# The gates' products of x made early and kept in DRAM, and a dense last chunk, in a recurrence with a mixture of experts

### What does this kernel compute?

```python
xW = einsum('ntd,dk->tnk', x, Wx) + b          # N = 32, T = 128, D = 128, 4 gates
a = xW[t] + h @ Wh                              # one step of the recurrence
c = sigmoid(f) * c + sigmoid(i) * tanh(g);  h = sigmoid(o) * tanh(c)
normed = h * rsqrt(mean(h * h) + 1e-8) * norm_weight
shared = relu(normed @ sw1 + sb1) @ sw2 + sb2   # 128 -> 512 -> 128
w, idx = top_2(sigmoid(normed @ router_w.T));  w = w / (sum(w) + 1e-6)
routed = sum over the two idx of w * (relu(normed @ ew1[e] + eb1[e]) @ ew2[e] + eb2[e])
out = x + shared + routed
```

### What was edited?

The product of x of groups 2 to 31 is made in steps 2 to 33: at step g TensorE transposes x of group g, at step g + 1 it makes the bias row and all four gates in a bank of the second layer, at step g + 2 ScalarE copies the bank out. Groups 2 and 3 stay in SBUF; the other 28 go to DRAM (256 KB each) through two staging tiles, the raw gate weights' own, and come back through a ring of two tiles. ScalarE copies them into the gates' bank in the third step of the group before. The loads are put in another order. The chunk of the last two groups goes: all eight experts are computed for both groups from the saved rows, 16 units in place of 11, and VectorE adds each with its weight, zero for the six that were not picked. There is no scatter, store or gather for them.

```diff
@@ -21,8 +21,10 @@
 G = T // GS
-CHUNKS = (8, 6, 8, 8, 2)
+CHUNKS = (8, 6, 8, 8)
 NC = len(CHUNKS)
+DENSE = G - sum(CHUNKS)
+FIRST_DENSE = sum(CHUNKS)
 QU = 4
...
@@ -124,7 +127,9 @@
             quads += [Quad(ready, c, QU * q, min(QU, tiles(c) - QU * q)) for q in range(quads_in(c))]
-        quads.sort(key=lambda q: (q.ready, q.chunk is not None, q.chunk or 0, q.first))
+        quads += [Quad(T + 4, None, n, QU, dense=True) for n in range(0, DENSE * E, QU)]
+        self.compare[NC] = T + 2
+        quads.sort(key=lambda q: (q.dense, q.ready, q.chunk is not None, q.chunk or 0, q.first))
         self.quads = quads
...
@@ -185,15 +194,36 @@
-def turns_x(s):
-    g = s // GS + 2
-    return g if s % GS == 3 and g < G else None
-def primes(s):
+FIRST_EARLY = 2
+STAGES, RING = 2, 2
+def early_turn(s):
+    return s if FIRST_EARLY <= s < G else None
+def early_product(s):
+    return early_turn(s - 1)
+def early_take(s):
+    return early_turn(s - 2)
+def kept(g):
+    return g < FIRST_EARLY + RING
+def fills_bank(s):
     g = s // GS + 1
-    return (g, s % GS) if g < G else None
+    return g if s % GS == 2 and FIRST_EARLY <= g < G else None
+def fetch_step(g):
+    return max(GS * (g - 1 - RING) + 3, g + 4)
...
@@ -260,6 +288,8 @@
         wx_raw, wh_raw = sb("wx_raw", [D, GATES * D]), sb("wh_raw", [D, GATES * D])
+        stage = [wx_raw, wh_raw]
+        ring = [sb(f"ring{i}", [D, GATES * D]) for i in range(RING)]
         wx, wh = sb("wx", [D, GATES * D]), sb("wh", [D, GATES * D])
...
@@ -358,6 +389,7 @@
         x_rows = nc.dram_tensor("x_rows", (G * 128, 2 * D), F16, kind="Internal").ap()
+        x_part = [nc.dram_tensor(f"x_part{g}", (D, GATES * D), F32, kind="Internal").ap() for g in range(G)]
         eo_sorted = [nc.dram_tensor(f"eo_sorted{i}", (tiles(i) * 128, D), F32, kind="Internal").ap() for i in range(NC)]
...
@@ -424,6 +467,11 @@
             load_x(3)
+            load_x(4)
+            for e in (SHARED, *range(E)):
+                sp.dma_start(w2_raw(slice(e, e + 1))[:, 0, :, :],
+                             (sw2 if e == SHARED else ew2[e]).rearrange("(k p) o -> p k o", p=128)).then_inc(s_w2_in, 16)
+            load_x(5)
             for p in range(3):
...
@@ -431,20 +479,24 @@
                 sp.dma_start(b_raw[row, ROW_B2 + SHARED, :], sb2.rearrange("(a m) -> a m", a=1)).then_inc(s_rows_in, 16)
-            for e in (SHARED, *range(E)):
-                sp.dma_start(w2_raw(slice(e, e + 1))[:, 0, :, :],
-                             (sw2 if e == SHARED else ew2[e]).rearrange("(k p) o -> p k o", p=128)).then_inc(s_w2_in, 16)
-            load_x(4)
             sp.wait_ge(s_consts, 2)
-            load_x(5)
             load_x(6)
             for s in range(PLAN.end):
+                g = early_take(s)
+                if g is not None and not kept(g):
+                    sp.wait_ge(s_early_taken, g - FIRST_EARLY + 1)
+                    sp.dma_start(x_part[g], stage[g % STAGES][:, :]).then_inc(s_stage[g % STAGES], 16)
+                for g in range(FIRST_EARLY + RING, G):
+                    if fetch_step(g) == s:
+                        sp.wait_ge(s_stage[g % STAGES], 16 * staged_before(g % STAGES, min(G, s - 1)))
+                        sp.wait_ge(s_bank, g - RING - FIRST_EARLY + 1)
+                        sp.dma_start(ring[g % RING][:, :], x_part[g]).then_inc(s_ring[g % RING], 16)
                 if s in ZERO_AT:
                     c = ZERO_AT.index(s)
                     sp.dma_start(x_sorted[c].rearrange("(u p) d -> p u d", p=128),
                                  zeros[:, :].unsqueeze(1).broadcast_to([128, tiles(c), 2 * D])).then_inc(s_zeroed[c], 16)
-                if s in PLAN.out_at and not PLAN.out_at[s].shared:
+                if s in PLAN.out_at and PLAN.out_at[s].routed:
                     q = PLAN.out_at[s]
...
@@ -462,14 +519,17 @@
                         sp.wait_ge(s_saved[q.s], 16)
+                    elif q.dense:
+                        for i in range(FIRST_DENSE // QU, G // QU):
+                            sp.wait_ge(s_saved[i], 16)
                     else:
                         sp.wait_ge(s_scatter[q.chunk], 32 * CHUNKS[q.chunk])
                     if q.i >= XT_SLOTS:
                         p = PLAN.quads[q.i - XT_SLOTS]
                         sp.wait_ge(s_z, p.unit0 + p.units)
-                    rows = slice(q.first * 128, (q.first + q.units) * 128)
-                    source = x_rows if q.shared else x_sorted[q.chunk]
-                    sp.dma_start_transpose(x_parts[q.i % XT_SLOTS][:, :, 0:q.units * 128], source[rows, :]).then_inc(s_parts[q.i % XT_SLOTS], 16)
+                    rows = slice(FIRST_DENSE * 128, G * 128) if q.dense else slice(q.first * 128, (q.first + q.units) * 128)
+                    source = x_sorted[q.chunk] if q.routed else x_rows
+                    sp.dma_start_transpose(x_parts[q.i % XT_SLOTS][:, :, 0:rows.stop - rows.start], source[rows, :]).then_inc(s_parts[q.i % XT_SLOTS], 16)
             sp.wait_ge(s_out, 16 * G)
...
@@ -589,17 +649,38 @@
                     nc.scalar.mul(x_row[:, g, 0, :], misc_ps[:, 0:D], rms[:, g:g + 1]).then_inc(s_hi, 1)
+                g = early_take(s)
+                if g is not None:
+                    act.wait_ge(s_early, g - FIRST_EARLY + 1)
+                    if kept(g):
+                        into = ring[g % RING]
+                    else:
+                        into = stage[g % STAGES]
+                        if g == FIRST_EARLY + RING:
+                            act.wait_ge(s_wx, 1)
+                            act.wait_ge(s_wh, 1)
+                        wait(act, s_stage[g % STAGES], 16 * staged_before(g % STAGES, g))
+                    nc.scalar.copy(into[:, :], eo_ps[g % 2][:, :]).then_inc(s_early_taken, 1)
+                g = early_turn(s)
+                if g is not None:
+                    act.wait_ge(s_early_turned, g - FIRST_EARLY + 1)
+                    wait(act, s_early, g - FIRST_EARLY - 1)
+                    nc.scalar.copy(x_t[g % 2][:, :], z_ps[0][:, 0:128]).then_inc(s_early_x, 1)
                 if s in PLAN.unit_at:
                     relu(*PLAN.unit_at[s])
-                if s in PLAN.out_at and not PLAN.out_at[s].shared:
+                if s in PLAN.out_at and PLAN.out_at[s].routed:
                     take_eo(PLAN.out_at[s])
                 g = turns_rows(s - 1)
                 if g is not None:
                     nc.scalar.activation(probs[:, g, :], raw_logits[:, g, :], ACT.Sigmoid, scale=rms[:, g:g + 1]).then_inc(s_probs, 1)
-                g = turns_x(s)
+                g = fills_bank(s)
                 if g is not None:
-                    act.wait_ge(s_misc, MISC.of("x", g) + 1)
-                    nc.scalar.copy(x_t[g % 2][:, :], misc_ps[:, 0:128]).then_inc(s_misc_read, 1)
+                    if kept(g):
+                        act.wait_ge(s_early_taken, g - FIRST_EARLY + 1)
+                    else:
+                        act.wait_ge(s_ring[g % RING], 16 * fetched_before(g % RING, g + 1))
+                    act.wait_ge(s_gates_act, GS * (g - 1))
+                    nc.scalar.copy(gate_ps[g % 2][:, :], ring[g % RING][:, :]).then_inc(s_bank, 1)
                 for j in part_step(s, 0):
...
@@ -860,6 +949,18 @@
+            def add_dense(q):
+                dve.wait_ge(s_l2, q.unit0 + q.units)
+                dve.wait_ge(s_route, NC * ROUTE + 13)
+                dve.wait_ge(s_shared, G // QU)
+                for j in range(q.units):
+                    e, i = divmod(q.first + j, DENSE)
+                    wait(dve, s_dense, q.first + j - DENSE + 1)
+                    here = x_all[:, FIRST_DENSE + i, :]
+                    nc.vector.scalar_tensor_tensor(here, eo_ps[q.i % 2][:, j * 128:(j + 1) * 128], comb_all[:, i, e:e + 1], here,
+                                                   ALU.mult, ALU.add).then_inc(s_dense, 1)
             def final(g):
...
@@ -932,11 +1036,31 @@
             pe.wait_ge(s_picks, 1)
-            start_bank(0)
+            start_bank(gate_ps[0])
             pe.wait_ge(s_wx, 1)
             pe.wait_ge(s_xt01, 1)
-            for k in range(GATES):
-                add_x(0, k)
+            add_x(gate_ps[0], 0)
+            def early(s):
+                if s == 0:
+                    pe.wait_ge(s_xt01, 2)
+                    start_bank(gate_ps[1])
+                    add_x(gate_ps[1], 1)
+                g = early_turn(s)
+                if g is not None:
+                    batch = [i for i, (a, z) in enumerate(X_BATCHES) if a <= g < z][0]
+                    pe.wait_ge(s_x[batch], 16 * (X_BATCHES[batch][1] - X_BATCHES[batch][0]))
+                    wait(pe, s_early_x, g - FIRST_EARLY)
+                    nc.tensor.transpose(z_ps[0][:, 0:128], x_all[:, g, :], ident[:, :]).then_inc(s_early_turned, 1)
+                g = early_product(s)
+                if g is not None:
+                    if g == FIRST_EARLY:
+                        pe.wait_ge(s_params, 1)
```

(95 more changed lines are left out.)

### What does the profiler show before the change?

How to read it: one execution, slowest core, us unless ns; L and a number is a source line. 1 busy time by engine, 2 the same in 40 slices (tenths; PEclk the granted TensorE clock), 3 DMA queues, 4 the chain that set the end, 5 groups by cost and what they waited for, 6 DMA issues and landing times.

```text
span 443.0 us, 14462 instructions
## 1 busy us (share of the span) xinstructions
PE 356.3 (80%) x5396; PEld 312.0 (70%) x5396; DVE 317.1 (72%) x1277; ACT 214.9 (49%) x626; POOL 156.0 (35%) x246
## 2 busy tenths in 40 slices
PE   3766665777756898999997799999979999999900
PEld 2545454567634787999986698988968989999900
DVE  6588777897987488777789876688798746644531
ACT  2343435745766445666554366655645434444400
POOL 5010100012562004710671076373004777400771
PEclk9999999996965799999999999999998999999975
DMA  4572480092114022732542144424313564642341
GB/s 158 189 212 87 134 194 2 24 288 89 38 37 108 1 48 57 134 75 50 100 90 67 49 116 105 90 57 96 81 43 73 146 129 111 146 109 61 86 129 31
DMA packets 83772, 42.51 MB, mean 96 GB/s; under 512 B 37843, under 2 KB 80247, under 8 KB 83706
## 3 DMA queue, kind: packets, MB, share of 16 engines
q1 hardware_dynamic: 79322, 32.68, 31.0%
q0 software_dynamic: 4096, 8.40, 6.8%
q10 hardware_dynamic: 288, 0.52, 0.3%
HBM read 11.63 MB, written 21.36 MB: 74 GB/s over the span
## 4 chain that ended last, share of the span: by engine, by line
PE 51%; DVE 29%; ACT 9%; issue 6%; DMA 3%; POOL 1%; DVEq 0%; POOLq 0%
PE gate_ps L961 6%; PE z_ps L1053 6%; PE z_ps L1056 5%; PE z_ps L1057 5%; PE z_ps L1060 5%; PE eo_ps L1089 5%; PE eo_ps L1085 5%; PE eo_ps L1086 5%; DVE h_lo L854 4%; ACT tanh_c L586 4%; DVE uv L881 4%; DVE gates L884 3%; PE gate_ps L921 3%; DVE h_a L889 3%; ACT gates L577 3%
## 5 line engine op out<-in xcount | busy, mean ns | idle before, releaser
L854 DVE SCALAR_TENSOR_TENSOR h_lo<-z_ps,h_hi 128x512 f16<-128x512 f32 x131 | 89.8, 685 | 32.4 <-ACT h_hi L565 32.4
L565 ACT ACTIVATE h_hi<-z_ps 128x512 f16<-128x512 f32 x131 | 77.5, 591 | 53.5 <-PE z_ps L1060 53.3
L1056 PE MATMUL z_ps<-x_parts,w 128*128 128x128 f16 x524 | 97.4, 223 | 0.0
L1060 PE MATMUL z_ps<-x_parts,w 128*128 128x128 f16 x524 | 97.0, 222 | 0.0
L1057 PE MATMUL z_ps<-x_parts,w 128*128 128x128 f16 x524 | 97.0, 222 | 0.0
L1085 PE MATMUL eo_ps<-w,h_hi 128*128 (+1 forms) x524 | 96.9, 221 | 0.0
L1089 PE MATMUL eo_ps<-w,h_lo 128*128 (+1 forms) x524 | 96.6, 221 | 0.1
L1086 PE MATMUL eo_ps<-w,h_hi 128*128 (+1 forms) x524 | 96.5, 221 | 0.0
L961 PEld LDWEIGHTS gate_ps<-h_a,wh_parts 128*128 128x128 f16 x1016 | 40.5, 100 | 62.3 <-DVE h_a L889 60.3
L528 POOL DMA_INDIRECT x_sorted<-x_row,place x64 | 63.6, 994 | 57.3 <-DVE place L837 40.0
L961 PE MATMUL gate_ps<-h_a,wh_parts 128*128 128x32 f16 x1016 | 47.3, 182 | 45.1 <-DVE h_a L889 45.0
(11 more groups left out here) (182 smaller groups left out, 690.0 us busy)
## 6 DMA issues: line engine op xcount, KB each, us to landing
eo_sorted<-taken SPq DMA_DIRECT2D x21, 256.0 KB
x_sorted<-zeros SPq DMA_DIRECT2D x3, 1472.0 KB, 8.2
x_all<-in_x_dram SPq DMA_DIRECT2D x32, 64.0 KB
w_raw<-in_L_ffn_ew_dram SPq DMA_DIRECT2D x2, 1024.0 KB, 7.7
x_rows<-x_row SPq DMA_DIRECT2D x8, 256.0 KB, 2.7
out_dram<-x_all SPq DMA_DIRECT2D x32, 64.0 KB
x_sorted<-zeros SPq DMA_DIRECT2D x1, 1216.0 KB, 12.2
hs<-in_L_ffn_ew_dram SPq DMA_DIRECT2D x4, 256.0 KB, 4.4
```

What stands on the lines that cost most here:

```text
L565: nc.scalar.activation(h_hi[u % H_SLOTS][:, :], z_ps[u % Z_SLOTS][:, :], ACT.Relu).then_inc(s_relu, 1)
L854: nc.vector.scalar_tensor_tensor(h_lo[u % H_SLOTS][:, :], z_ps[u % Z_SLOTS][:, :], 0.0, h_hi[u % H_SLOTS][:, :], ALU.max, ALU.subtract).th ...
L1056: nc.tensor.matmul(out_k, w1[0][k][:, e, :], parts[:, 0, cols], start=False, stop=False, skip_group_check=True)
L1060: last = nc.tensor.matmul(out_k, w1[1][k][:, e, :], parts[:, 0, cols], start=False, stop=(k == KT - 1), skip_group_check=True)
```

### What were the times without the change?

| | us |
|---|---|
| median of 3 runs | 448.67 (445.06 to 449.55) |
| the profiled execution | 445.08 |
| its span | 443.0 |
| TensorE busy | 356.3 (80%) |
| VectorE busy | 317.1 (72%) |
| ScalarE busy | 214.9 (49%) |
| GpSimd busy | 156.0 (35%) |
| first and last LSTM step on ScalarE | 12.8 and 336.3 |
| last issue of an output transfer | 436.0 |

### What happened to the run time?

The kernel now needs 3.0% more time.

The changed kernel takes 460.88 us (median of 4 runs, 457.84 to 463.34) against 447.5 us before (445.06 to 449.55): the ratio is 1.0298, with a 95% interval of 1.021 to 1.0386. It is slower by some 13 us. The profiled execution took 461.96 us with a span of 459.8 us (before: 445.08 and 443.0).

A forecast was written before the change was run, and what follows sets the result against it. Early steps were taken as bound by the recurrence's latency, steps 34 to 127 as close to TensorE-bound, the last 23 us as store, gather and sum: 448.7 + 34 − 24 − 5 = 453 us, range 438 to 467.

The forecast's parts named there:

- the growth of the early steps: Early steps: four products of x overfill TensorE's idle slot, so each of 30 steps grows about 0.65 us, +18 us.
- the gain of the later steps: Steps 34 to 127: relief of TensorE gives back 24 us of at most 40, 2.44 us a step.
- The stall: Step 8, near 34 us: ScalarE waits for a store behind SyncE's loads; recurrence stands until about 48 us, +14 us.
- The 2 us allowed for the zeroing of a DRAM buffer: Early steps: zeroing of x_sorted in front of later stores costs +2 us.
- The early part: Early steps: growth +18, wait for the first store +14 and zeroing +2, sum +34 us.
- The 40 us: Steps 34 to 127: most that TensorE's lost work could give back, 0.44 us a step times 90.
- The limit named: Steps 34 to 127: VectorE, busy 140.6 of 176 us, about 2.1 us a step, in order with the recurrence.
- The tail: Behind the steps: five units more cost 8 us, some 13 of the last 23 us go, net −5 us.
- The way to the other side: Steady steps bound by TensorE alone: full 40 us come back, time near 438 us; faster by over 1% given 0.28.

### Why was the prediction right, and where its sum was off?

The prediction was 453 us in a range of 438 to 467, slightly slower; 460.9 us was measured. The direction and the range hold, but that owes something to luck: the growth of the early steps was put 12 us too high and the gain of the later steps 16 us too high, and these two errors partly cancelled. (The terms as written add up to 453.7.)

**The stall: right, and the main cause.** It was said that SyncE would issue loads until about 45 us, that ScalarE would need the first store at the eighth step near 34 us, and that the recurrence would stand until 48 us, 14 us in all. It stood from 31.8 to 50.0 us, 18.1 us, and the chain that ended last runs through SyncE's issues there. With the stores issued by GpSimd instead the wait at that place fell to 1.9 us, step 9 began 16.4 us earlier, and the kernel took 451.4 us beside 446.2 us of the kernel before. The landing took longer than the 2.5 us allowed (4.4 us), and the step was reached earlier than the 34 us thought. The Trainium skill, "DMA: Bandwidth & Descriptors", section "Issuing engines are not separate DMA queues", says that transfers begun by different engines run on the same 16 DMA engines and that several issuers save only the sequencer's time of issue. The runs agree on the sharing: issued by GpSimd between the loads, stores landed in 5.2 to 5.5 us, beside 2.6 to 2.7 us once the loads were through, and steps 9 to 24 were 8 us longer than before the change. It adds that the time of issue is usually small beside the transfer. For one transfer the runs agree (0.32 us of issue for most stores, 2.1 to 2.3 us to land), but a store stands behind all the issues ahead of it: here they were worth 16.4 us at step 9, twice the 8 us of the slower steps.

**The growth of the early steps: wrong in size.** The step that failed is "each of 30 steps grows by about 0.65 us", +18 us (the figures it names give 0.7 us a step). It was read from four products in the set-up, 1.91 us. In the early steps the same four take 1.05 us, and TensorE still waits 0.35 us for the state; as long as in the set-up they take only for the first early product and right behind the stall, where the granted clock was 0.50 (1.2 GHz). With all products and copies made but nothing stored or fetched, the start of step 36 moved only from 92.3 to 98.0 us: 5.7 us, of which the fifteen steps from 9 to 24 had 0.4 us. The 2 us allowed for the zeroing of a DRAM buffer (x_sorted) ahead of later stores were of the right kind: ScalarE waited twice for stores issued behind it, 3.6 us in all. The early part together was put at 34 us and measured 28.6 us, the stall larger and the growth smaller than the terms said.

**The later steps: the step that failed most.** It was said that 24 of at most 40 us would come back in steps 34 to 127. Steps 36 to 127 gave 8.4 us. The 40 us were too high already as work: TensorE was 23.9 us less busy in these steps (213.0 to 189.1 us), 0.26 us a step and not 0.44. And only about a third of that came back as time. With the products left out and nothing put in their place the steps gave 10.7 us, so the relief of TensorE itself was overrated, and not what was put on the other engines underrated: with the bank's fill on ScalarE kept and the early products, stores and fetches left out the steps took 1.4 us more than without products, and 0.8 us less than in the changed kernel (the first of these two differences also holds the bias row and the dense last chunk). The limit named, VectorE's work in order with the recurrence, fits what the trace shows, but it was applied as an average of 2.44 us a step. The gain must be read stretch by stretch. Where TensorE was busy for 97 to 100% of the time a group of four steps (80 to 83) shrank from 9.5 to 8.2 us, 2.05 us a step, which is the pace of the first steps with no units at all: the chain of the recurrence is the next limit, 0.3 us away. Where VectorE splits weights or ranks experts (steps 36 to 63 and 84 to 95, 65 of 81 us and 32 of 37 us busy), nothing came back, although TensorE had 10 us less to do in the first of them. That VectorE alone held these steps is argued from its busy time and its order: the granted clock of TensorE was lower there too, 0.75 after 0.81 and 0.91 after 1.00.

**The tail: right.** Five units more for 8 us and 13 us less of store, gather and sum, −5 net, was predicted. With the dense chunk alone the kernel took 441.0 us beside 446.2 us, and the profiled stretch from the start of the last step on shrank by 4.1 us; in the changed kernel by 3.4 us. Both parts were sized well: in the changed kernel TensorE ended 9.4 us later behind that step, and 12.8 us less remained after its last matmul. One detail differs: the last gathers of the fourth chunk do not all go under the dense units: the last lands 2.5 us after TensorE's end, and it sets the end of the kernel.

**The way to the other side** was steps bound by TensorE alone, 438 us. The kernel without the products speaks against it: the later steps gave a quarter of the 40 us.

Of the profiled 16.8 us that the change costs, +28.6 lie before step 36 (22.9 from the stores and fetches, 5.7 the engines' early work), −8.4 in steps 36 to 127 and −3.4 behind. The main cause of the slowdown is the wait of ScalarE, in the middle of the recurrence, for a store that SyncE could not issue before its loads: 18.1 us. Without stores and fetches, with every bank filled from two kept products, the changed plan takes 437.8 us, 2.2% less than the kernel before (446.1 us). Whether more staging tiles, or stores moved behind the loads, would keep that with the transfers in place was not tried.

### What carries over to other kernels?

Before a new transfer is put in a queue's program, read in the trace until when that engine issues what stands ahead of it, and which engine in order will wait for the transfer's staging tile; two tiles are no cover for a queue that is busy for 17 us more. Price a relief of one engine stretch by stretch, by what is left as the limit there (here a chain of 2.05 us and VectorE's routing), and not by the busy time that goes. Take the price of an instruction from a row in the surroundings in which it will run, not from the set-up, and look how far its durations spread: one matmul of the product of x lasts from 272 to 561 ns in the trace of the kernel before.

### What did the runs show that was not expected?

- The clock fell with the stall: in the changed kernel TensorE was granted 0.72 from 32 to 42 us and 0.50 from 42 to 52 us, that is 1.2 of 2.4 GHz, when it had nothing to do, and was at 1.00 again from 62 us. The steps right behind the stall were slower with it: step 9 to 10 took 3.2 us, beside 2.06 us before and 2.35 us with the same early work and no transfers. The rows are windows of the changed kernel, for the tanh of the gates alone: window, length, ScalarE's busy us (count), granted clock, DMA share, GB/s.

```profile
32.00:42.00 10.00, 0.00 (x0) 0.72 0.28 79
42.00:52.00 10.00, 0.38 (x1) 0.50 0.37 126
52.00:62.00 10.00, 1.47 (x4) 0.75 0.40 117
62.00:72.00 10.00, 1.86 (x5) 1.00 0.52 184
```

- The same four float32 products have two prices, and the clock tells them apart. In the changed kernel, first the granted clock around two executions (window, length, busy us (count) of TensorE, its weight loads, VectorE, ScalarE and GpSimd, clock, DMA share, GB/s), then these executions:

```profile
51.00:53.30 2.30, 2.30 (x11) 2.09 (x12) 1.85 (x8) 1.41 (x5) 0.00 (x0) 0.50 0.35 125
58.00:60.00 2.00, 2.00 (x27) 1.80 (x27) 1.58 (x7) 1.47 (x7) 0.65 (x2) 1.00 0.35 131
51.53 1.92 PE L1024 MATMUL eo_ps<-x_t,wx 128*128 128x128 f32 x8
58.95 1.05 PE L1024 MATMUL eo_ps<-x_t,wx 128*128 128x128 f32 x8
```

The 1.91 us of the set-up, and 1.92 us at 20.11 us in the changed kernel, match the price at the lower level (1.2 GHz). The profile shows a granted clock of 1.00 there all the same, so that TensorE ran at the lower level in the set-up is argued from the durations and not shown by the clock. From 23.02 us on the product took 1.05 us.
